# Masked cosine attention over a graph: the diagonal of a maximum on ScalarE, a new order up to the first values, two more wall tiles, and the tiny term added once by VectorE

## The chip, the cores and the metric

The kernel runs on all 8 cores of one Trainium2 chip. Every core has its own 512 rows of x and of the adjacency matrix, and all of y; nothing is exchanged between cores. The metric is the device time of the slowest core in microseconds (us). A core has TensorE (matmuls, into PSUM), VectorE, ScalarE, GpSimd, and SyncE, which issues the DMAs. The profile calls them PE, DVE, ACT, POOL and SP.

## The reference

```python
def _l2norm(v):
    n = jnp.sqrt(jnp.sum(v * v, axis=-1, keepdims=True))
    return v / jnp.maximum(n, 1e-8)

h = jnp.maximum(_layernorm(x, axis=-1), 0.0)          # x: 4096 x 128
cos = _l2norm(h) @ _l2norm(y).T                       # y: 4096 x 128
masked = cos + (1.0 - adj) * -1e10                    # adj: 4096 x 4096, 0 or 1
P = jax.nn.softmax(masked, axis=-1)
x = x + 0.5 * (P @ y) + 0.5 * h
```

## The kernel before

The 4096 rows of y are 32 tiles of 128. For each tile t the core computes a block of transposed scores, 128 rows of y by its 512 rows of x, then the weights exp(score) where adj is 1 and 0 elsewhere, and then the products of the weights with y, which it sums over the tiles. As a cosine is at most 1, no maximum is subtracted. A last column of ones in v gives the sum of the weights.

Operands are split in two f16 parts, hi and lo, so scores are three matmuls of 512 columns (L599, L602, L605), and values three matmuls for each of the four row tiles (L630, L632, L633). For tile t:

- TensorE: `score(t)` into one of five PSUM banks `scores`. For a tile in `WALL_TILES` a fourth matmul (L609) subtracts a large number wherever adj is 0. GpSimd makes its operand from adj (`absences`, L246).
- ScalarE: `exp_scores(t)` in place (L340).
- VectorE: `mask(t)` multiplies by adj (L462), except for wall tiles.
- ScalarE: `weights_hi(t)` (L351), then VectorE: `weights_lo(t)` (L469), w_lo for short.
- TensorE: the 12 value matmuls of t into the two banks `sums`.

y is read in batches of four tiles. For batch b GpSimd scales the rows to unit length (`y_scales`, a power, L226; `to_unit`, L235), TensorE transposes them into the bank `turned` (`turn(b)`, L641), ScalarE takes `y_hi(b)` (L331) and VectorE `y_lo(b)` (L428). The values operand v is y times a scale in two parts (`v_hi` on ScalarE, L334, `v_lo` on VectorE, L432). That scale comes from the largest squared row norm of y: first of tiles 0 to 15, later of all 32. VectorE's `y_bound` reduces within a partition (L438) and writes the result times an identity matrix, bounded from below (the diagonal, L440). A matmul with ones spreads it to all partitions (L680, L711), `y_max` reduces again (L445), and GpSimd's `scale` takes a power (L251). When tile 16 is reached, VectorE multiplies `sums` by the ratio of the two scales (`rescale`, L454). `y_floor` (L422) bounds the squared norms, group by group; `y_squares` (L325, L410) computes them.

A row without neighbours must give the mean of y, so a tiny constant times the sum of all rows of y is added: GpSimd sums y (`fold`, L241; `y_total`, L311), TensorE adds it by four matmuls (`add_tiny`, L646), two in each bank.

The order of each engine is written by hand. TensorE runs, for t from 0: score(t + 5), at t = 0, 4, 8, ... also turn(t/4 + 2), then the values of t. At t = 0 the values come first. `score(t)` waits for `weights_lo(t - 5)`, which frees its bank. VectorE and ScalarE run a loop over t with a lag of one: mask(t) and weights_lo(t - 1); exp_scores(t) and weights_hi(t - 1). Beside these stand the squares, floors, y_hi, y_lo, v_hi and v_lo, placed by s = t + 1: y_hi and y_lo of batch s/4 + 1 where s is a multiple of 4, v of the tiles s - 1 to s + 2 where s % 4 is 1. After the last tile VectorE finishes each half of the rows: reciprocal (L565), weight (L570), result (L576).

SP issues all loads in one queue: x, y's chunks (tiles 0 to 3, 4 to 7, 8 to 15, 16 to 23, 24 to 31) and adj, two tiles to a transfer of 512 KB.

Of the kernel before, what the change touches and what calls it, by code (L numbers as in the profile page):

```python
# [7 lines left out]
P = 128  # L8
# [5 lines left out]
MT = M // P  # L14
# [32 lines left out]
FLOOR_GROUPS = ((0, 4), (4, 8), (8, 12), (12, 16), (16, 20), (20, 24), (24, 28), (28, 32))  # L47
# [3 lines left out]
WALL_TILES = (8, 9, 10, 11, 12, 14, 15, 17, 18, 20, 22, 24, 26, 28, 30)  # L51
# [3 lines left out]
LATE_SQUARES = {4: (16, 18), 5: (18, 20), 6: (20, 22), 7: (22, 24), 8: (24, 26), 9: (26, 28), 10: (28, 30),  # L55
                11: (30, 32)}
FLOOR_STEPS = {6: 4, 8: 5, 10: 6, 12: 7}
BOUND_STEP = 13

DEV_STEPS = (22, 23)  # L60


def build(nc, x, y, adj_t, out):
# [3 lines left out]
    with ExitStack() as ctx:  # L67
# [12 lines left out]
        tiny = sb("tiny", [P, P])  # L80
        neg_half = sb("neg_half", [P, MT])
# [69 lines left out]
        ymax_step, ymax_spread, ymax_done, y_scale_done = (sem("ymax_step"), sem("ymax_spread"), sem("ymax_done"),  # L151
# [4 lines left out]
        folded, total_done = sem("folded"), sem("total_done")  # L156
        scores_ready, exp_ready, masked = sem("scores_ready"), sem("exp_ready"), sem("masked")
# [21 lines left out]
        def _(sp):  # L179
# [14 lines left out]
            load_y(3)  # L194
            load_adj(2)
            load_adj(3)
            load_y(4)
            for k in range(4, MT // ADJ_STEPS):
                load_adj(k)
# [9 lines left out]
        def _(pool):  # L209
# [55 lines left out]
            y_scales(4)  # L265
# [3 lines left out]
            absences(10)  # L269
            y_scales(5)  # L270
            to_unit(4)
            absences(11)
            absences(12)
            y_scales(6)
            to_unit(5)
            fold(0)
            absences(14)
            absences(15)
            y_scales(7)
            to_unit(6)  # L280
            absences(17)
            fold(1)
            absences(18)
            scale(1)
            y_scales(8)
# [35 lines left out]
        def _(act):  # L321
# [56 lines left out]

            exp_scores(0)
            exp_scores(1)  # L380
            exp_scores(2)
            y_hi(1)
            weights_hi(0)
            act.wait_ge(y_scale_done, 1)
            v_hi(0, 1)
            weights_hi(1)
            v_hi(1, BATCH)
            for t in range(LAG + 2, MT):
# [3 lines left out]
                if s in LATE_SQUARES:  # L392
                    y_squares(*LATE_SQUARES[s])
                if s in DEV_STEPS:
                    deviations(NT - 2 + DEV_STEPS.index(s))
                if s % BATCH == 0 and s // BATCH + 1 < BATCHES:
                    y_hi(s // BATCH + 1)
                if s % BATCH == 1:
                    if s - 1 == EARLY_TILES:
                        act.wait_ge(y_scale_done, 2)  # L400
                    v_hi(s - 1, s - 1 + BATCH)
            for t in range(MT - LAG, MT):
                weights_hi(t)

        @block.vector
        def _(dve):
# [28 lines left out]
            def y_bound(t1, step):  # L435

                squares_done(t1)
# [86 lines left out]
            for t in range(LAG + 2, MT):  # L524
                s = t - LAG + 2
                mask(t)
                if s == BOUND_STEP + 1:
                    y_max(turned, 1)
# [223 lines left out]
```

## Time and profile before

| | us |
|---|---|
| median of 3 runs (73.16 to 73.48) | 73.18 |
| the profiled execution | 73.06 |
| its span, slowest core (3) | 71.3 |
| spans of the 8 cores | 69.6 to 71.3 |
| busy: TensorE, VectorE, ScalarE, GpSimd | 59.8, 58.7, 51.9, 47.3 |

The page is of the slowest core. A line of the timeline gives start and duration in us, the engine, the line of the kernel, the operation, what it writes and reads, and in brackets how long the engine had been idle and what ended that. "x3" means that three like instructions are merged. An engine's start-to-start distance is shorter than the duration of one, because ends overlap with the next start.

### The profile page before, as it was taken

Reading aid. Unit: us, or ns where it says so; the run is one execution under the profiler, and the core shown is the slowest. Engines: PE = TensorE matmul, PEld = TensorE weight load, DVE = VectorE, ACT = ScalarE, POOL = GpSimd, SP = SyncE. Lnnn points to the kernel's source line nnn. Section 1 sums busy time; section 2 is a strip of 40 time slices with the busy share of each in tenths; the row PEclk is TensorE's granted clock in tenths of the full one; section 3 lists DMA queues with packets and bytes.
Section 4 is the critical chain, followed back from the end, with each engine's and each line's share of the span. In section 5 each row is a group of like instructions: output and inputs, shape, how many; then the busy total and the mean of one; then the engine's idle time right before and its main releaser. Section 6 shows DMA issues by size and latency. Waiting matters only on the chain.

```text
span 71.3 us, 1631 instructions; the slowest of 8 cores (69.6 to 71.3 us)
## 1 busy us (share of the span) xinstructions
PE 59.8 (84%) x559; PEld 40.6 (57%) x559; DVE 58.7 (82%) x140; ACT 51.9 (73%) x133; POOL 47.3 (66%) x63
## 2 busy tenths in 40 slices
PE   0079999995998699979994899999999999999800
PEld 0033544533674486658663577686777866799700
DVE  0075859989999999999999969599989999996550
ACT  5139479867799799995962699949799999972000
POOL 5803947488956099999997999999963999100000
PEclk9999999999999999999999999999999999999999
DMA  0979999899999999999820000000000000000022
GB/s 8 274 189 289 389 285 182 269 326 402 386 315 345 345 345 352 303 343 326 310 78 0 0 5 0 0 9 0 0 0 0 0 0 9 0 0 0 5 75 72
DMA packets 3464, 11.11 MB, mean 156 GB/s; under 512 B 384, under 2 KB 640, under 8 KB 3456
## 3 DMA queue, kind: packets, MB, share of 16 engines
q1 hardware_dynamic: 3456, 11.01, 47.7%
q8 instruction: 4, 0.07, 0.3%
q14 instruction: 4, 0.03, 0.2%
HBM read 10.75 MB, written 0.26 MB: 154 GB/s over the span
## 4 chain that ended last, share of the span: by engine, by line
PE 59%; DVE 24%; issue 7%; DMA 4%; ACT 1%; DVEq 1%
PE scores L599 7%; PE sums L632 7%; PE scores L652 7%; PE sums L633 7%; PE sums L630 7%; DVE w_lo L469 7%; PE scores L602 7%; PE scores L605 7%; DVE scores L462 5%; DVE v L432 5%; DMA x_sb<-x 4%; PE scores L609 3%; PE turned L641 3%; DVE squares_y L410 2%; DVE yt_lo L428 2%
## 5 line engine op out<-in xcount | busy, mean ns | idle before, releaser
L630 PE MATMUL sums<-v,w_hi 128*128 128x129 f16 x128 | 23.4, 220 | 0.8 <-DVE v L432 0.8
L632 PE MATMUL sums<-v,w_hi 128*128 128x128 f16 x128 | 23.4, 222 | 0.0
L633 PE MATMUL sums<-v,w_lo 128*128 128x129 f16 x128 | 23.4, 218 | 0.0
L351 ACT ACTIVATE w_hi<-scores 128x512 f16<-128x512 f32 x32 | 19.1, 597 | 4.5 <-DVE scores L462 4.3
L469 DVE SCALAR_TENSOR_TENSOR w_lo<-scores,w_hi 128x512 f16<-128x512 f32 x32 | 21.7, 680 | 0.5
L340 ACT ACTIVATE scores<-scores 128x512 f32<-128x512 f32 x32 | 19.0, 597 | 0.0
L599 PE MATMUL scores<-xt_hi,yt_hi 128*128 128x512 f16 x32 | 12.2, 380 | 2.8 <-DVE w_lo L469 2.6
L630 PEld LDWEIGHTS sums<-v,w_hi 128*128 128x128 f16 x128 | 12.4, 96 | 3.7 <-issue 1.2
L632 PEld LDWEIGHTS sums<-v,w_hi 128*128 128x128 f16 x128 | 12.4, 97 | 2.6
L633 PEld LDWEIGHTS sums<-v,w_lo 128*128 128x128 f16 x128 | 12.7, 99 | 0.0
L605 PE MATMUL scores<-xt_hi,yt_lo 128*128 128x512 f16 x32 | 12.1, 379 | 0.0
L602 PE MATMUL scores<-xt_lo,yt_hi 128*128 128x512 f16 x32 | 12.1, 379 | 0.0
L462 DVE TENSOR_TENSOR scores<-scores,adj 128x512 f32<-128x512 f32 x17 | 11.7, 687 | 0.2 <-ACT scores L340 0.2
L241 POOL TENSOR_TENSOR y_fold<-y_fold,y_sb 128x512 f32<-128x512 f32 x8 | 11.3, 1418 | 0.2
L226 POOL TENSOR_TENSOR unit_scale_y<-floored_y,neg_half 128x4 f32<-128x4 f32 (+1 forms) x9 | 8.6, 962 | 4.3 <-DVE floored_y L422 4.1
L246 POOL TENSOR_SCALAR absent<-adj 128x512 bf16<-128x512 f32 x15 | 9.7, 651 | 0.8 <-DMA adj<-adj_t 0.8
L432 DVE SCALAR_TENSOR_TENSOR v<-y_sb,y_scale,v 128x512 f16<-128x512 f32 (+2 forms) x9 | 9.5, 1061 | 0.0
L652 PE MATMUL scores<-warm 128*128 128x512 f16 x16 | 6.0, 535 | 4.0 <-DMA x_sb<-x 4.0
L235 POOL TENSOR_TENSOR unit_y<-y_sb,unit_scale_y 128x512 f32<-128x512 f32 (+1 forms) x8 | 8.6, 1072 | 0.5
L331 ACT CAST yt_hi<-turned 128x512 f16<-128x512 f32 x7 | 4.1, 585 | 3.3 <-PE turned L641 3.3
L334 ACT ACTIVATE v<-y_sb,y_scale 128x512 f16<-128x512 f32 (+2 forms) x9 | 6.1, 677 | 0.0
L652 PEld LDWEIGHTS scores<-warm 128*128 128x128 f16 x16 | 1.9, 126 | 6.9 <-issue 6.1
(80 smaller groups left out, 81.4 us busy)
## 6 DMA issues: line engine op xcount, KB each, us to landing
adj<-adj_t SPq DMA_DIRECT2D x16, 512.0 KB, 17.5
y_sb<-y SPq DMA_DIRECT2D x3, 512.0 KB, 11.0
y_sb<-y SPq DMA_DIRECT2D x2, 256.0 KB, 4.2
x_sb<-x SPq DMA_DIRECT2D x1, 256.0 KB, 3.1
out<-result SPq DMA_DIRECT2D x2, 128.0 KB, 2.0
```

The costliest lines, as they stand in the source:

```text
L340: act.activation(weights_of(t), scores[t % SLOTS][:], ACT.Exp, scale=1.0 / SCALE ** 2).then_inc(exp_ready, 1)
L351: act.activation(w_hi[:, t % W_SLOTS, :], weights_of(t), ACT.Copy, scale=PSCALE).then_inc(hi_ready, 1)
L432: dve.scalar_tensor_tensor(v[:, t0:t1, D + 1:VW], y_sb[:, t0:t1, :], scale_of(t0), v[:, t0:t1, 0:D], ALU.mult, ALU.subtract).then_inc(v_re ...
L462: dve.tensor_tensor(weights_of(t), weights_of(t), adj[:, t, :], ALU.mult).then_inc(masked, 1)
L469: dve.scalar_tensor_tensor(w_lo[:, t % W_SLOTS, :], weights_of(t), PSCALE, w_hi[:, t % W_SLOTS, :], ALU.mult, ALU.subtract).then_inc(lo_re ...
L599: pe.matmul(s[:], yt_hi[:, tile], xt_hi[:], start=True, stop=False)
L602: pe.matmul(s[:], yt_hi[:, tile], xt_lo[:], start=False, stop=False)
L605: last = pe.matmul(s[:], yt_lo[:, tile], xt_hi[:], start=False, stop=t not in WALL_TILES)
L630: pe.matmul(bank[:, o:o + ACC_W], hi, high, start=(t == 0 and j % PER_BANK == 0), stop=False, skip_group_check=True)
L632: pe.matmul(bank[:, o:o + D], hi, low, start=False, stop=False, skip_group_check=True)
L633: return pe.matmul(bank[:, o:o + ACC_W], lo, high, start=False, stop=(t == MT - 1), skip_group_check=True)
L652: pe.matmul(bank[:], warm[:, 0:P], warm[:], start=True, stop=True)
```

## The change

1. The diagonal of the maximum is computed by ScalarE (`y_diagonal`, a scaled copy of the identity), from the floored squares; `y_bound` has only the reduction, and reads `floored_y`.
2. The order up to the first values is another on TensorE (spread matmul ahead of turn(1), two warming matmuls removed), ScalarE and VectorE. The second maximum moves: diagonal in ScalarE's step 13, spread after the values of 12 (was 11), y_max in VectorE's step 14 (was 13), `turn(5)` at t = 14 (was 12).
3. Floor groups of 8 tiles in two places; late squares one step later.
4. SP issues adjacency for tiles 4 to 7 ahead of y's fourth chunk, and for tiles 8 to 11 ahead of the fifth.
5. Tiles 6 and 7 become wall tiles. GpSimd's list is reordered.
6. The tiny term: one matmul into `turned` in front of the values of 27, a copy by ScalarE in its step 28, two adds by VectorE into `sums` in its step 29, for which the values of 28 wait.

```diff
-FLOOR_GROUPS = ((0, 4), (4, 8), (8, 12), (12, 16), (16, 20), (20, 24), (24, 28), (28, 32))
+FLOOR_GROUPS = ((0, 4), (4, 8), (8, 16), (16, 20), (20, 24), (24, 32))
-WALL_TILES = (8, 9, 10, 11, 12, 14, 15, 17, 18, 20, 22, 24, 26, 28, 30)
+WALL_TILES = (6, 7, 8, 9, 10, 11, 12, 14, 15, 17, 18, 20, 22, 24, 26, 28, 30)
-LATE_SQUARES = {4: (16, 18), 5: (18, 20), 6: (20, 22), 7: (22, 24), 8: (24, 26), 9: (26, 28), 10: (28, 30),
-                11: (30, 32)}
-FLOOR_STEPS = {6: 4, 8: 5, 10: 6, 12: 7}
+LATE_SQUARES = {5: (16, 18), 6: (18, 20), 7: (20, 22), 8: (22, 24), 9: (24, 26), 10: (26, 28), 11: (28, 30),
+                12: (30, 32)}
+FLOOR_STEPS = {7: 3, 9: 4, 13: 5}
 BOUND_STEP = 13
+BOUND_TURN = 5
+TINY_TILE = MT - 4
...
             load_adj(1)
-            load_y(3)
             load_adj(2)
             load_adj(3)
+            load_y(3)
+            load_adj(4)
+            load_adj(5)
             load_y(4)
...
@@ GpSimd, after scale(0), y_scales(3), to_unit(2)
-            y_scales(4)
+            absences(6)
+            absences(7)
             to_unit(3)
             absences(8)
             absences(9)
             absences(10)
+            absences(11)
+            y_scales(4)
+            to_unit(4)
+            absences(12)
             y_scales(5)
-            to_unit(4)
-            absences(11)
-            absences(12)
-            y_scales(6)
             to_unit(5)
-            fold(0)
             absences(14)
             absences(15)
-            y_scales(7)
-            to_unit(6)
+            fold(0)
             absences(17)
             fold(1)
+            y_scales(6)
+            to_unit(6)
             absences(18)
             scale(1)
-            y_scales(8)
             absences(20)
...
@@ ScalarE
+            def y_diagonal(step):
+                act.wait_ge(ymax_reduced, step + 1)
+                act.activation(ymax_diag[:], ident[:], ACT.Copy, scale=ymax_p[:, 0:1]).then_inc(ymax_diagonal, 1)
             exp_scores(0)
+            act.wait_ge(consts_ready, 6)
+            y_diagonal(0)
             exp_scores(1)
-            exp_scores(2)
+            weights_hi(0)
             y_hi(1)
-            weights_hi(0)
             act.wait_ge(y_scale_done, 1)
             v_hi(0, 1)
+            exp_scores(2)
             weights_hi(1)
             v_hi(1, BATCH)
...
+                if s == BOUND_STEP + 1:
+                    y_diagonal(1)
...
+                if t == TINY_TILE:
+                    act.wait_ge(total_spread, 1)
+                    act.copy(tiny_row[:], turned[:, 0:ACC_W]).then_inc(tiny_row_done, 1)
...
@@ VectorE
-            def y_bound(t1, step):
-                squares_done(t1)
-                dve.tensor_reduce(ymax_p[:], sumsq_y[:, 0:t1], AX.X, ALU.max).then_inc(ymax_step, 1)
-                dve.wait_ge(ymax_step, 2 * step + 1)
-                dve.tensor_scalar(ymax_diag[:], ident[:], ymax_p[:, 0:1], Y_FLOOR, ALU.mult,
-                                  ALU.max).then_inc(ymax_step, 1)
+            def y_bound(t1):
+                dve.wait_ge(y_floored, [f1 >= t1 for _, f1 in FLOOR_GROUPS].index(True) + 1)
+                dve.tensor_reduce(ymax_p[:], floored_y[:, 0:t1], AX.X, ALU.max).then_inc(ymax_reduced, 1)
...
+            def add_tiny(i):
+                dve.wait_ge(tiny_row_done, 1)
+                if i == 0:
+                    dve.wait_ge(summed_late, 1)
+                else:
+                    dve.wait_ge(summed, TINY_TILE)
+                row_sums = sums[i][:, 0:PER_BANK * ACC_W].rearrange("p (j w) -> p j w", w=ACC_W)
+                dve.tensor_tensor(row_sums, row_sums, tiny_row[:].unsqueeze(1).to_broadcast([P, PER_BANK, ACC_W]),
+                                  ALU.add).then_inc(tiny_added, 1)
...
-            y_bound(EARLY_TILES, 0)
             y_floor(2)
+            y_bound(EARLY_TILES)
             mask(0)
             y_max(sums[0], 0)
+            mask(1)
+            weights_lo(0)
             y_lo(1)
-            weights_lo(0)
-            mask(1)
             v_lo(0, 1, 1)
-            y_floor(3)
+            weights_lo(1)
             mask(2)
-            weights_lo(1)
             v_lo(1, BATCH, 2)
             for t in range(LAG + 2, MT):
                 s = t - LAG + 2
                 mask(t)
-                if s == BOUND_STEP + 1:
+                weights_lo(t - LAG)
+                if s == BOUND_STEP + 2:
                     y_max(turned, 1)
-                weights_lo(t - LAG)
...
                 if s == BOUND_STEP:
-                    y_bound(MT, 1)
-                if s == BOUND_STEP + 2:
+                    y_bound(MT)
+                if s == BOUND_STEP + 4:
                     dve.wait_ge(y_scale_done, 2)
...
+                if t == TINY_TILE + 1:
+                    add_tiny(0)
+                    add_tiny(1)
...
@@ TensorE
             keep_warm(scores[3], 3)
+            pe.wait_ge(ymax_diagonal, 1)
+            pe.matmul(sums[0][:, 0:P], ones[:], ymax_diag[:], start=True, stop=True).then_inc(ymax_spread, 1)
             turn(1)
-            pe.wait_ge(ymax_step, 2)
-            pe.matmul(sums[0][:, 0:P], ones[:], ymax_diag[:], start=True, stop=True).then_inc(ymax_spread, 1)
             score(3)
             keep_warm(scores[4], 3)
             score(4)
-            keep_warm(turned, 2)
             for t in range(MT):
...
-                if t % BATCH == 0 and 2 < b < BATCHES:
-                    if t == BOUND_STEP - 1:
-                        pe.wait_ge(ymax_done, 2)
+                if t % BATCH == 0 and 2 < b < BATCHES and b != BOUND_TURN:
                     turn(b)
+                if t == BOUND_STEP + 1:
+                    pe.wait_ge(ymax_done, 2)
+                    turn(BOUND_TURN)
+                if t == TINY_TILE - 1:
+                    pe.wait_ge(total_done, 1)
+                    pe.wait_ge(y_split, BATCHES + 1)
+                    pe.matmul(turned[:, 0:ACC_W], tiny[:], y_total[:], start=True, stop=True).then_inc(total_spread, 1)
...
+                        if t == TINY_TILE and j % PER_BANK == 0:
+                            pe.wait_ge(tiny_added, j // PER_BANK + 1)
...
+                        if t == TINY_TILE - 1 and j == PER_BANK - 1:
+                            last.then_inc(summed_late, 1)
...
-                if t == BOUND_STEP - 2:
-                    pe.wait_ge(ymax_step, 4)
+                if t == BOUND_STEP - 1:
+                    pe.wait_ge(ymax_diagonal, 2)
                     pe.wait_ge(y_split, 6)
                     pe.matmul(turned[:, 0:P], ones[:], ymax_diag[:], start=True, stop=True).then_inc(ymax_spread, 1)
...
-                pe.wait_ge(total_done, 1)
-                for j in row_tiles:
-                    add_tiny(j)
```

## Rows read from the trace of the kernel before

**Rows 1.** The page: the span, and the busy time of the engines.

```profile
span 71.3 us, 1631 instructions; the slowest of 8 cores (69.6 to 71.3 us)
...
PE 59.8 (84%) x559; PEld 40.6 (57%) x559; DVE 58.7 (82%) x140; ACT 51.9 (73%) x133; POOL 47.3 (66%) x63
```

**Rows 2.** Table by stage: us, busy times, TensorE's granted clock, DMA share, GB/s.

```profile
20.00:25.00 5.00, 4.07 (x44) 2.69 (x42) 5.00 (x15) 4.58 (x14) 1.90 (x4) 1.00 1.01 344
...
35.00:40.00 5.00, 3.73 (x41) 2.50 (x39) 4.96 (x9) 3.08 (x7) 4.60 (x6) 1.00 0.13 52
...
45.00:50.00 5.00, 5.00 (x54) 3.66 (x52) 4.14 (x9) 3.99 (x9) 4.92 (x6) 1.00 0.01 3
```

**Rows 3.** VectorE's timeline: start, us, line, operation, out and in, idle before.

```profile
12.50 0.80 DVE L440 TENSOR_SCALAR ymax_diag<-ident,ymax_p 128x128 bf16<-128x128 f32 x1
...
16.38 0.81 DVE L432 SCALAR_TENSOR_TENSOR v<-y_sb,y_scale,v 128x128 f16<-128x128 f32 x1
...
18.90 0.68 DVE L462 TENSOR_TENSOR scores<-scores,adj 128x512 f32<-128x512 f32 x1
```

**Rows 4.** ScalarE's timeline, up to 14, same columns.

```profile
7.51 0.40 ACT L367 ACTIVATE unit_x<-relu,unit_scale_x 128x128 f32<-128x128 f32 x1 [0.48 <-POOL unit_scale_x L256]
...
12.07 1.56 ACT L340 ACTIVATE scores<-scores 128x512 f32<-128x512 f32 x3
```

**Rows 5.** TensorE's timeline, up to the first values.

```profile
13.76 0.22 PE L680 MATMUL sums<-ymax_diag,ones 128*128 128x128 bf16 x1
...
17.33 0.22 PE L630 MATMUL sums<-v,w_hi 128*128 128x129 f16 x1 [0.75 <-DVE v L432]
```

**Rows 6.** GpSimd's timeline, 14 to 22.5.

```profile
14.39 0.55 POOL L251 TENSOR_TENSOR y_scale<-ymax_all,neg_half 128x1 f32<-128x1 f32 x1 [1.17 <-DVE ymax_all L445]
14.90 1.02 POOL L226 TENSOR_TENSOR unit_scale_y<-floored_y,neg_half 128x4 f32<-128x4 f32 x1
...
20.65 1.88 POOL L246 TENSOR_SCALAR absent<-adj 128x512 bf16<-128x512 f32 x3 [0.77 <-DMA adj<-adj_t]
```

**Rows 7.** Timeline of all engines: two of VectorE's v, and a fold.

```profile
22.60 0.74 DVE L432 SCALAR_TENSOR_TENSOR v<-y_sb,y_scale,v 128x512 f16<-128x512 f32 x1
...
36.27 1.27 POOL L241 TENSOR_TENSOR y_fold<-y_fold,y_sb 128x512 f32<-128x512 f32 x1
36.30 1.79 DVE L432 SCALAR_TENSOR_TENSOR v<-y_sb,y_scale,v 128x512 f16<-128x512 f32 x1
```

**Rows 8.** TensorE's timeline, waits after the first values, and turn(5).

```profile
24.59 0.39 PE L599 MATMUL scores<-xt_hi,yt_hi 128*128 128x512 f16 x1 [0.63 <-DVE w_lo L469]
...
39.53 0.39 PE L599 MATMUL scores<-xt_hi,yt_hi 128*128 128x512 f16 x1 [1.27 <-DVE w_lo L469]
...
40.41 0.60 PE L641 MATMUL turned<-ident,unit_y 128*128 128x128 f32 x4
```

**Rows 9.** ScalarE and VectorE after turn(5), the timelines together.

```profile
41.05 0.59 ACT L331 CAST yt_hi<-turned 128x512 f16<-128x512 f32 x1 [0.72 <-PE turned L641]
...
41.66 0.69 DVE L428 TENSOR_TENSOR yt_lo<-turned,yt_hi 128x512 f16<-128x512 f32 x1 [0.61 <-ACT yt_hi L331]
...
42.87 0.68 DVE L469 SCALAR_TENSOR_TENSOR w_lo<-scores,w_hi 128x512 f16<-128x512 f32 x1
```

**Rows 10.** VectorE's timeline, the rescale and the end.

```profile
45.90 0.88 DVE L454 TENSOR_SCALAR sums<-sums,scale_ratio 128x256 f32<-128x256 f32 x2 [0.86 <-PE sums L633]
...
66.71 0.17 DVE L565 RECIPROCAL inverse<-sums 128x2 f32<-128x2 f32 x1 [1.31 <-PE sums L633]
...
67.45 0.16 DVE L565 RECIPROCAL inverse<-sums 128x2 f32<-128x2 f32 x1
```

**Rows 11.** ScalarE's timeline, exp(29).

```profile
60.57 0.61 ACT L340 ACTIVATE scores<-scores 128x512 f32<-128x512 f32 x1
```

**Rows 12.** TensorE's timeline, step 27's first matmul and the tiny term.

```profile
62.79 0.22 PE L630 MATMUL sums<-v,w_hi 128*128 128x129 f16 x1
...
65.20 0.66 PE L646 MATMUL sums<-y_total,tiny 128*128 128x129 f32 x4
```

More of the change, by code:

```diff
@@ L80, in build @@
         tiny = sb("tiny", [P, P])
+        tiny_row = sb("tiny_row", [P, ACC_W])
         neg_half = sb("neg_half", [P, MT])
@@ L150, in build @@
                                                      sem("y_split"))
-        ymax_step, ymax_spread, ymax_done, y_scale_done = (sem("ymax_step"), sem("ymax_spread"), sem("ymax_done"),
+        ymax_reduced, ymax_diagonal, ymax_spread, ymax_done, y_scale_done = (sem("ymax_reduced"), sem("ymax_diagonal"), sem("ymax_spread"), sem("ymax_done"),
                                                            sem("y_scale_done"))
@@ L156, in build @@
         folded, total_done = sem("folded"), sem("total_done")
+        total_spread, tiny_row_done = sem("total_spread"), sem("tiny_row_done")
+        summed_late, tiny_added = sem("summed_late"), sem("tiny_added")
         scores_ready, exp_ready, masked = sem("scores_ready"), sem("exp_ready"), sem("masked")
@@ L193, in _ @@
             load_adj(1)
-            load_y(3)
             load_adj(2)
             load_adj(3)
+            load_y(3)
+            load_adj(4)
+            load_adj(5)
             load_y(4)
-            for k in range(4, MT // ADJ_STEPS):
+            for k in range(6, MT // ADJ_STEPS):
                 load_adj(k)
@@ L642, in turn @@
                 last.then_inc(y_turned, 1)
-            def add_tiny(j):
-                bank, o = rows_sums(j)
-                pe.matmul(bank[:, o:o + ACC_W], tiny[:], y_total[:], start=False, stop=False, skip_group_check=True)
             def keep_warm(bank, count):
```

## The prediction

> **What bounds the kernel now.** I read three views in this order. First the page's busy shares and the table by stage [rows 1, 2]: no engine is busy for the whole span, so the bound has to be read stage by stage. VectorE is busy through the stretches up to 38 us, TensorE from about 40 to 67 us. Second the timelines up to the first value matmuls: they start at 17.33 us and waited for v [rows 5]. Third the places where TensorE sat idle after that: it waited for w_lo at 24.59 and, for 1.27 us, at 39.53 [rows 8]. So there are four stages: a chain up to the first values; VectorE until about 24.6; the two close together until 39.5; TensorE until 67.2, with a short tail on VectorE. I name a TensorE step by its tile: step t is score(t+5), then a turn where there is one, then the values of t. Step t's score needs w_lo(t), because it reuses that bank. From rows 8 a score with its wall takes 0.88 (39.53 to 40.41), one without it 0.22 less; a values block takes 0.69 (3.5 of them lie between 62.79 and 65.20 [rows 12]); a turn is 0.44. VectorE's operations on 512 columns follow each other at 0.60 (41.66 to 42.87 is two) [rows 9], ScalarE's at 0.5 (three in 1.56) [rows 4].
>
> **Diagonal and order up to the first values.** Now: VectorE's diagonal runs 12.50 to 13.30 and holds the engine for 0.72; the spread matmul runs at 13.76 behind turn(1), the scale at 14.39 [rows 3, 5, 6]. Changed: floor of tiles 8 to 16 at 12.30, the reduction over it 12.50 to 12.67 (the floor costs the chain the 0.2 that it puts ahead). ScalarE has finished its first exponential at about 12.6 and writes the diagonal. No row shows this form; the nearest is the scaled copy of 128 columns, 0.40 [rows 4], the far bound VectorE's 0.80 [rows 3]; I take 0.40, the same engine and width. That gives 13.1. The spread goes ahead of turn(1) and starts at 13.2, after the warming matmuls; maximum 13.46 to 13.75, scale done 14.4, so 0.5 earlier than now. Then VectorE goes on without a hole: mask(1) 13.7, w_lo(0) 14.3, y_lo(1) 14.9, v_lo(0) 15.5 to 15.8 (16.2 if it runs as long as the 0.81 of now). score(4) waits for y_lo(1), so it runs 15.65 to 16.3, and the first values start at 16.3, **1.0 earlier**. The two warming matmuls that go are in a hole.
>
> A rule speaks against this part. The Trainium skill, ScalarE: Activation LUTs, Rules for kernel authors, puts multiplications and maxima on VectorE as the faster engine; here the rows have 0.80 on VectorE and 0.40 on ScalarE. By the rule this part would give nothing, by the rows it takes 0.72 off VectorE.
>
> **VectorE's stage.** After v_lo(0), w_lo(1), mask(2) and v_lo(1..3), mask(3) starts at 17.75 instead of 18.90 [rows 3]. Then y_lo(2), mask(4), w_lo(3), one square, v_lo(4..7), mask(5), w_lo(4): six of 0.60, 0.2, and a v_lo. The v_lo is the uncertain one: 0.74 alone, 1.79 beside the fold that GpSimd starts at 36.27 [rows 7]; here two absences lie beside it, and I take 0.9. w_lo(4) ends near 23.1 against 24.54 now (the wait at 24.59, rows 8): **1.4 earlier**.
>
> **Walls of 6 and 7.** VectorE loses two masks, 1.2; TensorE gains two matmuls, 0.43, at steps 1 and 2. That costs nothing: with four values (2.75), four scores, three of them with wall (3.25), and a turn, 6.4 in all, it comes to step 4 at 22.7, ahead of w_lo(4). GpSimd gains two absences of 0.63 (three took 1.88 [rows 6]). These start at about 17.1, when to_unit(2) ends, and are ready at 17.7 and 18.3; TensorE needs them at 18.7 and 20.3. From w_lo(4) on TensorE is then the slower engine: steps 4 to 11 are 8 values (5.5), 6 scores with wall (5.2), those of 13 and 16 without (1.3), two turns (0.9), 12.9 in all, from 23.2 on, so values(11) end at 36.1 instead of 38.05 (**1.95 earlier**). VectorE has 2 masks less, no second diagonal (0.57) and two floors less, and w_lo(12) lands at 35.9 to 36.5 instead of 39.48. So the 1.27 idle of rows 8 goes too (0 to 0.4 of it may stay). Up to here the change has **gained about 3.1**.
>
> **Adjacency ahead of y's last chunks.** SP's queue is one stream and its bytes don't change. adj tiles 4 to 7 come one transfer of 512 KB earlier, tiles 16 to 23 of y two later, tiles 24 to 31 two later. One transfer takes 1.5 (at the 344 GB/s of rows 2). GpSimd waited until 20.65 for adj tiles 8 and 9 [rows 6]; that place in the queue is now that of tiles 10 and 11, so tiles 8 and 9 land at 19.1, y's chunk of 16 to 23 at 17.6, that of 24 to 31 at 22.1. The first users, the squares, move one step later, to about 19.7 and 26.9. Cost nothing; were y's chunk over 2.1 later than this, ScalarE would wait in step 4.
>
> **GpSimd's order.** A power on 4 columns takes 1.01 and on one 0.55 [rows 6], so on 8 about 1.6 (an estimate by that slope; 2.0 if each pair of calls saved nothing). to_unit(2) then ends at 17.05 to 17.5, turn(2) is wanted at 17.6. absences(18) is ready at 37.5 for a matmul at 38.3. Nothing waits.
>
> **turn(5) moved from step 12 to step 14.** It waits for the second maximum, whose spread matmul now comes after values(12), at 37.7; VectorE, which is early, idles for it, and it is done at 38.3. turn(5) starts at 39.9, after score(19). What hangs on it is in rows 8 and 9: turn 40.41, yt_hi 41.05, yt_lo 41.66, mask, w_lo(15) from 42.87 to 43.55, which is 3.14 in all. score(20) in step 15 needs this w_lo. Today three steps lie between. In the changed kernel only the turn and values(14) do, 0.44 + 0.69. TensorE therefore idles 3.14 + 0.05 - 1.13 = **2.06 in front of score(20)**. The three small operations on the scales and v_lo(16..19) then stand ahead of w_lo(16), which costs 0.2 more. The rescale follows as today. Sum at values(16): -1.95 - 1.27 + 2.06 + 0.2, **-1.0**. From there to step 27 TensorE is the bound as before [rows 2].
>
> **The tiny term.** Let T be the start of step 27 (values(27) start at 62.79 [rows 12]). It removes 2 x 0.50 of TensorE (65.20 to 65.70, two blocks). It adds one such matmul at T, 0.25, ending at T + 0.4, and then a wait that nobody has today: ScalarE copies the result in its step 28, in front of exp(29). Today exp(29) starts at 60.57 [rows 11], 2.2 ahead of T; in the changed kernel ScalarE stands until T + 0.45, and exp(29), w_hi(28), exp(30), and all that follows stand behind it. With a copy of 0.3: exp(29) T + 0.75, w_hi(28) done T + 1.86; VectorE mask(29) T + 1.4, w_lo(28) T + 2.0 to 2.6; the two adds, which no row shows; the rescale has the same place and width, 0.88 for two [rows 10], pitch 0.4 each (bounds 0.2 and 0.6, by the small and the 512-column rows); w_lo(29) T + 3.4, mask(31) T + 4.0, w_lo(30) T + 4.6, w_lo(31) after w_hi(31) T + 5.37 to 6.05. TensorE: values(28) T + 3.1, values(29) T + 4.1, values(30) T + 5.3, the first half of 31 T + 6.1 to 6.42, the last half at T + 7.1. Today the first half of 31 ends at 66.04 (65.70 + 0.34), T + 3.25. The second reciprocal came 1.41 after this (67.45 [rows 10]), at T + 4.66, since VectorE is busy with the first half's finish. The same 1.41 now gives T + 7.83. **The tail is 3.17 longer.**
>
> **Sum.** -1.0 + 3.2 = +2.2 on the profiled execution's 73.06 (span 71.3 and 1.8 around it; 0.12 below the median of the runs shown): **75.3 us**. Upstream I allow 0.6 either way, in the tail 0.5.
>
> **Rivals.**
> 1. ScalarE isn't ahead at step 28, so its wait is hidden: **faster**. Then the tail gives back two blocks less one matmul, but VectorE's finish of the first half keeps all but 0.25: 73.06 - 1.0 - 0.25 = 71.8. It decides once ScalarE comes to the copy at T or later. Against it: the 2.2 in rows 11, 12. Chance 0.07.
> 2. The stall in front of score(20) is covered: 75.3 - 2.06 = 73.2, no difference. It needs VectorE to take w_lo(15) ahead of y_lo(5), which its order forbids. 0.05.
> 3. The gain up to step 12 is eaten by the shared read path: the v_lo beside GpSimd take 1.79 and not 0.9 [rows 7], three of them, and the gain of 3.1 shrinks to 1.6: 76.8. For it: the long v of today. Against it: the places where GpSimd now does powers. 0.10. The Trainium skill, SBUF — State Buffer, Who interferes with whom, has it that a VectorE instruction with two SBUF inputs contends with GpSimd's reads; rows 7 agree.
> 4. TensorE's clock falls in the new idle times of 2.1, from 2.4 to 1.2 GHz: the last 1.5 tiles or so take 1.0 more, 76.3. Against it: after the 1.27 idle its score ran at full rate, with a granted clock of 1.00 in that stretch [rows 2, 8]. 0.06.
>
> **How the numbers follow.** The forecast has 0.72 and its own range 74.5 to 76.1. Rivals 3 and 4 lie above, the upper end takes most of them in: 76.8. Below, a tail with adds of 0.2 and an upstream gain of 1.6 gives 74.0; rivals 1 and 2 stay out. About 0.5% (0.37 us) can be told from no change here. Faster 0.07 (rival 1), same 0.05 (rival 2), slower 0.88.
>
> **What would show it.** First values at 16.3; mask(3) near 17.8; TensorE idle in front of score(20) of about 2, released by w_lo; ScalarE idle for over 2 ahead of its copy of 129 columns, released by TensorE; exp(29) after step 27 began; idle times of TensorE in front of the values of 28 to 31. If ScalarE doesn't wait there, the sign is wrong. If the idle ahead of score(20) is under 1, or the gain ahead of it is far from 3.1, the size is.

## Result: slower by 5.6%, and the profile after

| | before | after |
|---|---|---|
| median of 4 runs each, us | 73.28 (73.16 to 73.48) | **77.52** (76.55 to 77.77) |
| without the run of 77.77, us | | 77.34 (76.55 to 77.69) |
| ratio, 95% interval | | 1.056 (1.050 to 1.062) |
| profiled execution, us | 73.06 | 77.34 |
| its span on the slowest core, us | 71.3 (core 3) | 75.6 (core 0) |
| lowest mean clock of a core | 0.988 | 0.953 |

The forecast was 75.3 with a range of 74.0 to 76.8: the sign was right, the time lies above the range. The run of 77.77 counts as one in a slower state that some executions of any kernel here are in, and the ratio above and all medians, ranges and ratios below leave such runs out, so the changed kernel enters every difference with 77.34.

The page of the changed kernel, span and busy times, and the granted clock in 40 slices. Each engine lost share [rows 1]; new are the 7, 5, 8 and the 6, 5 in the clock's line:

```profile
span 75.6 us, 1618 instructions; the slowest of 8 cores (73.2 to 75.6 us)
...
PE 61.2 (81%) x553; PEld 41.5 (55%) x553; DVE 56.5 (75%) x136; ACT 52.9 (70%) x136; POOL 47.5 (63%) x63
...
PEclk9999999999999999999999975899999999996599
```

So the next view is span and clock of each core:

```profile
core 0: 75.6 us, clock 0.953
core 1: 75.2 us, clock 0.953
core 2: 74.4 us, clock 0.973
core 3: 73.2 us, clock 0.988
...
core 7: 74.5 us, clock 1.000
```

TensorE's timeline of core 0, the waits and what follows them (rows 8 and 12 are those of before):

```profile
16.63 0.22 PE L661 MATMUL sums<-v,w_hi 128*128 128x129 f16 x1
...
24.11 0.39 PE L630 MATMUL scores<-xt_hi,yt_hi 128*128 128x512 f16 x1 [0.87 <-DVE w_lo L498]
...
37.38 0.39 PE L630 MATMUL scores<-xt_hi,yt_hi 128*128 128x512 f16 x1 [0.25 <-DVE w_lo L498]
...
41.20 0.60 PE L672 MATMUL turned<-ident,unit_y 128*128 128x128 f32 x4
...
44.39 0.51 PE L630 MATMUL scores<-xt_hi,yt_hi 128*128 128x512 f16 x1 [1.91 <-DVE w_lo L498]
44.70 0.63 PE L633 MATMUL scores<-xt_lo,yt_hi 128*128 128x512 f16 x1
...
64.24 0.44 PE L723 MATMUL turned<-y_total,tiny 128*128 128x129 f32 x2
...
67.28 0.22 PE L661 MATMUL sums<-v,w_hi 128*128 128x129 f16 x1 [1.91 <-DVE sums L482]
```

The first values start a little earlier than at 17.33 [rows 5], the wait for w_lo(4) is still there, the one of 1.27 [rows 8] has shrunk to 0.25. Two waits of 1.91 are new: in front of score(20), released by w_lo(15), and in front of values(28), released by the adds. Behind the first the score's matmuls follow each other at about 0.43, where they did at 0.22.

The same timeline of all eight cores, reduced to marks (medians over the cores, us from each core's own start; before, then after):

| | first value | score(9) | score(17) | score(20) | score(21) | score(31) | last value ends |
|---|---|---|---|---|---|---|---|
| before | 17.06 | 24.32 | 39.37 | 44.26 | 45.81 | 61.30 | 67.25 |
| after | 16.73 | 24.21 | 37.48 | 44.50 | 46.56 | 61.87 | 70.77 |
| after, stretch by stretch against before | -0.33 | +0.22 | -1.78 | +2.13 | +0.51 | -0.18 | +2.95 |

score(9) is the first score that waits for w_lo(4), score(17) the one that waits for w_lo(12). The last row is the difference of the stretches that end at the mark.

### The profile page after: what moved, and what is told of

It is laid out like the page before. It is cut to its first block, busy times and chain, and to the rows that moved or that the text cites. A ratio compares the mean times of both kernels' runs of the same rounds, so it can differ in the third digit from the quotient of the medians.

```text
span 75.6 us, 1618 instructions; the slowest of 8 cores (73.2 to 75.6 us)
## 1 busy us (share of the span) xinstructions
PE 61.2 (81%) x553; PEld 41.5 (55%) x553; DVE 56.5 (75%) x136; ACT 52.9 (70%) x136; POOL 47.5 (63%) x63
## 4 chain that ended last, share of the span: by engine, by line
PE 39%; DVE 20%; ACT 16%; DMA 11%; issue 8%; SPq 2%; DVEq 1%; ACTq 0%
DMA y_sb<-y 11%; PE sums L661 7%; PE sums L663 6%; PE sums L664 6%; ACT scores L349 5%; DVE scores L491 5%; PE scores L630 5%; ACT w_hi L360 5%; PE scores L633 5%; PE scores L636 5%; DVE w_lo L498 4%; PE scores L640 3%; DVE v L453 3%; DVE squares_y L431 2%; ACT squares_y L334 2%
## 5 line engine op out<-in xcount | busy, mean ns | idle before, releaser
L661 PE MATMUL sums<-v,w_hi 128*128 128x129 f16 x128 | 25.3, 229 | 1.9 <-DVE sums L482 1.9
L663 PE MATMUL sums<-v,w_hi 128*128 128x128 f16 x128 | 25.4, 231 | 0.0
L664 PE MATMUL sums<-v,w_lo 128*128 128x129 f16 x128 | 25.3, 229 | 0.0
L661 PEld LDWEIGHTS sums<-v,w_hi 128*128 128x128 f16 x128 | 13.0, 101 | 5.4 <-DVE w_lo L498 2.6
L663 PEld LDWEIGHTS sums<-v,w_hi 128*128 128x128 f16 x128 | 13.1, 102 | 2.8 <-issue 0.3
L491 DVE TENSOR_TENSOR scores<-scores,adj 128x512 f32<-128x512 f32 x15 | 10.4, 690 | 3.0 <-ACT scores L349 3.0
L255 POOL TENSOR_SCALAR absent<-adj 128x512 bf16<-128x512 f32 x17 | 11.2, 668 | 0.0
L235 POOL TENSOR_TENSOR unit_scale_y<-floored_y,neg_half 128x4 f32<-128x4 f32 (+2 forms) x7 | 8.1, 1177 | 4.3 <-DVE floored_y L443 4.2
L453 DVE SCALAR_TENSOR_TENSOR v<-y_sb,y_scale,v 128x512 f16<-128x512 f32 (+2 forms) x9 | 7.2, 798 | 0.0
L640 PE MATMUL scores<-absent,wall 128*128 128x512 bf16 x17 | 6.7, 394 | 0.0
L449 DVE TENSOR_TENSOR yt_lo<-turned,yt_hi 128x512 f16<-128x512 f32 x7 | 4.8, 684 | 2.4 <-ACT yt_hi L340 2.4
## 6 DMA issues: line engine op xcount, KB each, us to landing
adj<-adj_t SPq DMA_DIRECT2D x16, 512.0 KB, 17.5
```

What stands on the lines that cost most here:

```text
L255: pool.tensor_scalar(absent[:, i, :], adj[:, t, :], -1.0, 1.0, ALU.add, ALU.mult).then_inc(absent_done, 1)
L491: dve.tensor_tensor(weights_of(t), weights_of(t), adj[:, t, :], ALU.mult).then_inc(masked, 1)
L661: pe.matmul(bank[:, o:o + ACC_W], hi, high, start=(t == 0 and j % PER_BANK == 0), stop=False, skip_group_check=True)
L663: pe.matmul(bank[:, o:o + D], hi, low, start=False, stop=False, skip_group_check=True)
L664: return pe.matmul(bank[:, o:o + ACC_W], lo, high, start=False, stop=(t == MT - 1), skip_group_check=True)
```

## Experiments: the two new waits

Each time is compared with runs of the kernel before on the same chip. **turn(5) back** and **tiny term back** each undo one of the two, **both back** undoes both. In the first and third ScalarE's second diagonal stands ahead of v_hi in its step 12.

```diff
# turn(5) back (the second maximum goes back by one step on ScalarE, VectorE and TensorE)
-                if t % BATCH == 0 and 2 < b < BATCHES and b != BOUND_TURN:
+                if t % BATCH == 0 and 2 < b < BATCHES:
+                    if b == BOUND_TURN:
+                        pe.wait_ge(ymax_done, 2)
                     turn(b)
-                if t == BOUND_STEP + 1:
-                    pe.wait_ge(ymax_done, 2)
-                    turn(BOUND_TURN)
# tiny term back (four matmuls behind values(30); ScalarE's copy and VectorE's adds go)
+                pe.wait_ge(total_done, 1)
+                for j in row_tiles:
+                    add_tiny(j)
                 values_ready(MT - 1)
```

> The changed kernel with the second maximum and turn(5) where they were: diagonal in ScalarE's step 12, spread matmul after values(11), y_max in VectorE's step 13, turn(5) in TensorE's step 12. Theory A (the wait in front of score(20), 1.9 us, and the slower clock behind it on some cores, 1.4 us): both go, 77.5 falls to 74.0 to 75.2, TensorE has no idle time over 0.5 us between the first values and step 27, and the granted clock stays at 1.00 up to there. Theory B (the wait only takes the place of one that comes anyway, as VectorE or GpSimd is late there): over 76.5.

> The changed kernel with the tiny term as it was, four matmuls of TensorE at the end, no copy by ScalarE, no adds by VectorE. Theory A (ScalarE standing for 2.8 us in front of exp(29) makes the tail 3.2 us longer): 74.0 to 74.6, from step 27's start to the second reciprocal 4.7 us instead of 7.9. Theory B (the tail is long because the clock is low there, and the copy is only one of several waits): over 75.5.

> Both undone, the rest of the change kept. Theory A: the two are all of the loss, and what is left is the gain up to step 12, 2 to 3 us: 70.3 to 71.5. Theory B (the gain ahead of step 12 is lost again in the second half, where TensorE is the bound): 72.8 to 73.6, as before the change.

Measured: turn(5) back 75.85 (75.72 to 75.91), ratio 1.038 (1.034 to 1.042), above the expectation. Tiny term back **74.39** (74.02 to 74.54), ratio 1.017 (1.009 to 1.025), as expected: the last values end 5.94 behind score(31) as in the kernel before, and the wait of 1.91 in front of score(20) is still there. Both back **73.23** (72.97 to 73.95, 10 runs), ratio 1.002 (0.998 to 1.006), 2 above the expectation.

The misses have one cause; in "turn(5) back" the clock is added to it (0.72 from 66 to 72 us on its slowest core). Both back, core 7, the timelines of ScalarE, VectorE and TensorE, a line of each:

```profile
35.93 0.40 ACT L391 ACTIVATE ymax_diag<-ident,ymax_p 128x128 bf16<-128x128 f32 x1 [1.87 <-DVE ymax_p L456]
...
36.98 0.75 DVE L450 SCALAR_TENSOR_TENSOR v<-y_sb,y_scale,v 128x512 f16<-128x512 f32 x1 [1.09 <-ACT v L343]
...
38.99 0.39 PE L624 MATMUL scores<-xt_hi,yt_hi 128*128 128x512 f16 x1 [1.37 <-DVE w_lo L495]
```

The diagonal needs the second maximum, ScalarE stood 1.87 for it, v_hi stood behind it, VectorE waited 1.09 for v_hi and TensorE 1.37 for w_lo: my edit had made a wait of its own, so these two kernels can't price what they leave. The next pair mends it.

**Diagonal behind v_hi.** "Clean" is both back with ScalarE's diagonal one place later.

```diff
# against "both back"
-                if s == BOUND_STEP:
-                    y_diagonal(1)
 ...
                     v_hi(s - 1, s - 1 + BATCH)
+                if s == BOUND_STEP:
+                    y_diagonal(1)
```

> Both undone as in e3, but ScalarE's second diagonal stands behind v_hi(12..15) in its step 12, not ahead of it. In e3 ScalarE stood 1.87 us for the reduction there, v_hi(12..15) came late, VectorE idled 1.09 and TensorE 1.37 in front of score(17). Theory (this wait was the experiment's own, and hid the gain of the rest of the change): 71.9 to 72.4, score(17) about 1.1 earlier counted from the first values. Rival (VectorE is late there in any case): 72.9 to 73.3.

Measured **72.37** (72.05 to 72.61, 6 runs), ratio 0.987 (0.984 to 0.989). So everything in the change but the later turn(5) with its second maximum and the tiny term gains 1.0. "Tiny term back" differs from it by turn(5) and its second maximum: 74.39 - 72.37 = **2.0 for turn(5)** (2.2 by the ratios, as the two ran on different chips). score(17) to score(20) takes 4.89 here and 7.0 there. Where clean still waits, core 0, TensorE:

```profile
38.09 0.39 PE L624 MATMUL scores<-xt_hi,yt_hi 128*128 128x512 f16 x1 [0.58 <-DVE w_lo L495]
...
51.36 0.39 PE L624 MATMUL scores<-xt_hi,yt_hi 128*128 128x512 f16 x1 [0.46 <-DVE w_lo L495]
```

**The tiny term's matmul three steps earlier.** Which of the tail's parts costs: ScalarE that stands, or VectorE's adds?

```diff
# against the changed kernel
-                if t == TINY_TILE - 1:
+                if t == TINY_TILE - 4:
                     pe.wait_ge(total_done, 1)
```

> The changed kernel with the tiny matmul three steps earlier, in front of the values of 24. ScalarE then finds its input ready in step 28 and stands for nothing; its copy, VectorE's two adds and TensorE's wait for them stay. Theory (the 2.8 us that ScalarE stands are nearly all of the tail's loss): 74.7 to 75.4 against 77.5 and against the 74.5 of e2. Rival (the two adds and their wait are the loss): over 76.3.

Measured **74.76** (74.41 to 75.41), ratio 1.021 (1.016 to 1.026), 2.6 below the changed kernel. Core 0, the timelines of ScalarE, VectorE, TensorE:

```profile
60.69 0.27 ACT L422 COPY tiny_row<-turned 128x129 f32<-128x129 f32 x1
...
63.95 0.78 DVE L482 TENSOR_TENSOR sums<-sums,tiny_row 128x258 f32<-128x258 f32 x2 [1.16 <-PE sums L664]
...
64.53 0.22 PE L661 MATMUL sums<-v,w_hi 128*128 128x129 f16 x1 [0.35 <-DVE sums L482]
66.57 0.23 PE L661 MATMUL sums<-v,w_hi 128*128 128x129 f16 x1 [0.33 <-DVE w_lo L498]
67.34 0.23 PE L661 MATMUL sums<-v,w_hi 128*128 128x129 f16 x1 [0.25 <-DVE w_lo L498]
```

The copy waits for nothing; in the changed kernel it is the line below, core 0's ScalarE, with exp(29) behind it:

```profile
64.72 0.27 ACT L422 COPY tiny_row<-turned 128x129 f32<-128x129 f32 x1 [2.78 <-PE turned L723]
64.88 0.59 ACT L349 ACTIVATE scores<-scores 128x512 f32<-128x512 f32 x1
```

The whole tail costs 77.34 - 74.39 = 2.9, so ScalarE's standing makes 2.6 of it and the adds, with the three short waits left behind them, about 0.4. These prices are differences between whole kernels and hold what the clock does in each, which the next experiments take apart. By the marks of cores whose clock held, score(25) to the last value takes 15.0 in the kernel before, 15.9 here and 17.5 in the changed kernel: 1.6 for ScalarE's standing and 0.8 for what is left.

## Experiments: the clock

The marks hold one more thing. From score(20) to score(21) cores 0 and 1 take 2.88 and 2.73, the other six 1.79; from score(31) to the end cores 3, 5 and 7 take 8.37 to 8.38, the other five 8.9 to 9.3. The granted clock says why. Table by stretch, core 0, behind either wait (us, busy times of PE, PEld, DVE, ACT, POOL, granted clock, DMA share, GB/s):

```profile
43.00:44.00 1.00, 0.00 (x0) 0.00 (x0) 1.00 (x3) 1.00 (x3) 1.00 (x2) 1.00 0.03 8
44.00:45.00 1.00, 0.61 (x2) 0.26 (x3) 0.97 (x5) 1.00 (x4) 0.92 (x2) 0.77 0.00 0
45.00:46.00 1.00, 1.00 (x4) 0.33 (x3) 1.00 (x2) 1.00 (x4) 1.00 (x1) 0.50 0.00 0
...
66.00:72.00 6.00, 4.72 (x48) 4.08 (x48) 4.70 (x11) 2.59 (x5) 0.00 (x0) 0.72 0.00 0
```

And core 3 in the same stretches, with a wait as long:

```profile
44.00:48.00 4.00, 3.79 (x37) 2.71 (x38) 3.96 (x11) 3.55 (x8) 3.92 (x4) 1.00 0.01 4
66.00:72.00 6.00, 3.03 (x45) 2.35 (x41) 4.09 (x12) 0.92 (x2) 0.00 (x0) 0.96 0.09 30
```

0.50 is 1.2 GHz, 1.00 is 2.4. Ahead of the fall TensorE had stood for 1.91. To price it I put matmuls on zeros into unused columns of a bank into the idle times: they lengthen no wait, as long as they end before w_lo or the adds do (score(17) to score(20) stays at 7.01).

```diff
# against the changed kernel; "fill first wait" has only the first of the two
+                if t == BOUND_STEP + 2:
+                    fill(sums[0], 18)
                 if 0 < t < MT - AHEAD:
                     score(t + AHEAD)
 ...
+                if t == TINY_TILE:
+                    fill(scores[(TINY_TILE - 1) % SLOTS], 18)
```

> The changed kernel with 18 matmuls of zeros, 252 columns each (about 1.9 us), in each of the two waits: in front of score(20), and in front of the values of 28. They need nothing that the kernel waits for, and add zero. Clock theory (the engine's idle time is what lowers its clock, at a cost of up to 1.4 us behind the first wait and 0.5 in the tail): granted clock 1.00 on all cores, the cores' spans within about 1 us of each other, 75.4 to 76.2. Rival (the clock falls for another reason, or its fall costs nothing as VectorE is the bound there): 77.2 to 77.8.

> The changed kernel with the 18 matmuls of zeros only in front of score(20). Clock theory: 1.00 there on all cores, while the clock can still fall in the tail; 76.3 to 77.0, between e4's 76.1 and 77.5. If the clock behind the first wait doesn't matter: 77.2 to 77.7.

Measured: both waits filled **76.14** (75.81 to 76.54), ratio 1.043 (1.036 to 1.049). The first alone **76.31** (76.28 to 76.41), ratio 1.043 (1.038 to 1.049). Both times are as expected; the spans with both filled lie 1.5 apart (73.0 to 74.5), where I had said about 1. On all eight cores of that execution score(20) to score(21) takes 1.80 and score(31) to the end 8.38. Both filled, core 0, table by stretch:

```profile
44.00:48.00 4.00, 3.87 (x33) 2.64 (x33) 3.97 (x10) 3.77 (x8) 3.92 (x5) 1.00 0.00 0
62.00:70.00 8.00, 7.42 (x96) 6.17 (x94) 4.50 (x9) 3.87 (x8) 0.00 (x0) 1.00 0.00 0
```

The first wait alone filled, core 0:

```profile
44.00:48.00 4.00, 3.92 (x37) 2.66 (x35) 3.96 (x11) 3.54 (x8) 3.92 (x4) 1.00 0.02 4
66.00:72.00 6.00, 4.51 (x48) 4.37 (x48) 4.68 (x14) 1.57 (x3) 0.00 (x0) 0.72 0.00 1
```

The clock costs 77.34 - 76.14 = **1.2**: 1.0 of it goes with the first wait. In the tail it stays low here and the kernel is only 0.2 from the one with both filled, which lies inside the spread of the runs; on a core that falls there the tail takes 0.5 to 0.9 longer (8.9 to 9.3 against 8.4), and why so little of it reaches the kernel's time is open. The executions of the changed kernel agree: in those of 77.34 and 77.69 the slowest core has a mean clock of 0.953, in the one of 76.55 no core is below 0.970. The fall is not certain. "Tiny term back" has the first wait, as long, and in its profile every core shows 1.00 at 44 to 48 (the lowest mean clock of a core in that execution is 0.991, against 0.953 here). That kernel differs from the changed one only some 20 us later, and in "the tiny term's matmul three steps earlier", which has the wait too, one core of eight fell (2.88 from score(20) to score(21)), so the instructions around the wait don't settle whether a core falls. What does is left open.

## Experiments: what the gain ahead of score(17) is made of

All of these start from clean (72.37).

**Walls of 6 and 7 back to VectorE's masks.**

```diff
-WALL_TILES = (6, 7, 8, 9, 10, 11, 12, 14, 15, 17, 18, 20, 22, 24, 26, 28, 30)
+WALL_TILES = (8, 9, 10, 11, 12, 14, 15, 17, 18, 20, 22, 24, 26, 28, 30)
 ...
-            absences(6)
-            absences(7)
```

> e5 with tiles 6 and 7 masked by VectorE again, and without GpSimd's two operations for them. If VectorE's time up to step 9 bounds this stage, two masks of 0.6 come back: 0.5 to 1.2 us slower than e5 (TensorE would have been only 0.4 to 0.9 behind). If it doesn't, within 0.3 of e5.

Measured **71.79** (71.38 to 71.92), ratio 0.978 (0.975 to 0.982): 0.6 faster, where I expected slower or no difference. The walls do what they should at the head: first value to score(9) takes 7.47 with them and 7.82 without. score(9) to score(17) gives back 0.2 (13.65 and 13.47), and clean's wait of 0.46 at 51.36 (above), where a v_lo runs 1.86 beside two folds, isn't in this kernel's profile: in clean three of eight cores have it (score(21) to score(25) takes 6.8 there and 6.2 on the others), and these three end last; here all eight take 6.2. So the gain at the head doesn't reach the end; that the other way round is 0.6 better is measured, why it is so much I can only argue, by these waits.

**SP's queue in its old order.**

```diff
-            load_adj(2)
-            load_adj(3)
-            load_y(3)
-            load_adj(4)
-            load_adj(5)
-            load_y(4)
+            load_y(3)
+            load_adj(2)
+            load_adj(3)
+            load_y(4)
```

> e5 with SP's order of before (y's last two chunks earlier). Prediction's view: the order costs and gives nothing, within 0.3 of e5. Rival: GpSimd's absences come late, TensorE waits for the wall of 8 or 9, up to 0.8 us slower.

Measured 72.46 (71.87 to 72.54), ratio 0.987 (0.983 to 0.990): no difference to clean, as expected.

**The reduction ahead of the floor.** In the changed kernel the floor of eight columns lies ahead of the reduction. Core 0, VectorE, then clean's, core 0:

```profile
11.99 0.81 DVE L443 TENSOR_SCALAR floored_y<-sumsq_y 128x8 f32<-128x8 f32 x1
12.84 0.17 DVE L459 TENSOR_REDUCE ymax_p<-floored_y 128x1 f32<-128x16 f32 x1
```

```profile
12.19 0.94 DVE L440 TENSOR_SCALAR floored_y<-sumsq_y 128x8 f32<-128x8 f32 x1
```

It took 0.81 and 0.94, not 0.2. GpSimd's to_unit(1) runs beside it (core 0):

```profile
11.58 1.20 POOL L244 TENSOR_TENSOR unit_y<-y_sb,unit_scale_y 128x512 f32<-128x512 f32 x1
```

The two end together, at 12.78 and 12.80, and they do so on seven cores, where the floor takes 0.81 to 0.94. On core 7 the squares came late, to_unit(1) was over at 12.83, and the same floor stood alone:

```profile
13.30 0.17 DVE L443 TENSOR_SCALAR floored_y<-sumsq_y 128x8 f32<-128x8 f32 x1
```

The edit lets the reduction read the squares themselves, with one more column that holds the least value, and puts the floor behind mask(0):

```diff
-        sumsq_y = sb("sumsq_y", [P, MT])
+        sumsq_all = sb("sumsq_all", [P, MT + 1])
+        sumsq_y = sumsq_all[:, 1:MT + 1]
 ...
-                dve.tensor_reduce(ymax_p[:], floored_y[:, 0:t1], AX.X, ALU.max).then_inc(ymax_reduced, 1)
+                squares_done(t1)
+                dve.tensor_reduce(ymax_p[:], sumsq_all[:, 0:t1 + 1], AX.X, ALU.max).then_inc(ymax_reduced, 1)
 ...
-            y_floor(2)
             y_bound(EARLY_TILES)
             mask(0)
+            y_floor(2)
```

> e5 with the reduction ahead of the floor: the least value lies in a column beside the squares, so the reduction takes it in, and floor(8..15) moves behind mask(0). In the changed kernel this floor took 0.81 to 0.94 us beside GpSimd's to_unit(1), where I had put 0.16, and held up ScalarE's diagonal. Theory (this is why the first values came only 0.3 earlier instead of 1.0): diagonal 0.6 to 0.8 earlier, first values 0.4 to 0.7 earlier, 71.8 to 72.2. Rival (the next wait, y_hi(1) and y_lo(1) behind turn(1), takes over at once): first values the same, 72.2 to 72.5.

Measured **71.16** (70.61 to 71.32), ratio 0.971 (0.966 to 0.976), 1.2 below clean and below what I expected. VectorE, core 3:

```profile
13.11 0.17 DVE L460 TENSOR_REDUCE ymax_p<-sumsq_all 128x1 f32<-128x17 f32 x1
...
13.82 0.16 DVE L443 TENSOR_SCALAR floored_y<-sumsq_all 128x8 f32<-128x8 f32 x1
```

The same floor now takes 0.16. On this core to_unit meets a square ahead of it instead (0.95 for one), so the contention hasn't gone everywhere. From the last squares to the first values it is 3.9 (core 3, 12.98 to 16.90), 4.9 in clean (core 0, 12.09 to 16.95) and 5.1 in the kernel before (core 3, 12.20 to 17.33), in the middle of the cores 4.0, 4.9 and 5.1; the first value comes at 15.96 in the middle of the cores, against 16.91. Here the head's gain does reach the end.

**Seven of GpSimd's eight folds left out.**

```diff
+                if b < 7:
+                    return
-                pool.wait_ge(folded, b + 1)
+                pool.wait_ge(folded, 1)
                 pool.tensor_tensor(y_fold[:], y_fold[:], batch(y_sb, b), ALU.add).then_inc(folded, 1)
```

> e5 with seven of GpSimd's eight folds left out, so the tiny term is of one batch of y only. Theory (VectorE's operations with a second SBUF read stand while a fold reads): no v over 1.1 us, the waits for w_lo at score(17) and score(25) (0.6 and 0.46) shrink, 71.4 to 72.1. Rival (the folds cost nothing, VectorE makes it up): 72.2 to 72.5.

Measured **71.56** (71.43 to 71.73), ratio 0.978 (0.974 to 0.982), 0.8 below clean. The wait of 0.58 at score(17) is gone (score(13) to score(17) 6.26, 7.01 in clean), and one of 0.55 at score(21) has come, behind a v_lo of 1.79 that runs beside the fold that is left; it gives back 0.7 (score(20) to score(21) 2.26, 1.55 in clean). What reaches the end is that no core has clean's wait at score(25). GpSimd is also early without the folds, so the 0.8 is not the price of the shared reads alone. The floor of the last eight columns, core 0, in clean and then in this kernel:

```profile
34.96 0.61 DVE L440 TENSOR_SCALAR floored_y<-sumsq_y 128x8 f32<-128x8 f32 x1
```

```profile
34.45 0.16 DVE L442 TENSOR_SCALAR floored_y<-sumsq_y 128x8 f32<-128x8 f32 x1
```

In clean it takes 0.61 on the seven cores where a fold had started ahead of it, and 0.16 on core 6, where it started 0.01 ahead of the fold.

**Put together**: clean, walls of 6 and 7 back, the reduction first, and fold(1) behind absences(20).

```diff
# against "walls of 6 and 7 back", beside the edit of "the reduction ahead of the floor"
             absences(17)
-            fold(1)
             y_scales(6)
 ...
             absences(20)
+            fold(1)
             fold(2)
```

> e7 with e6's edit, and fold(1) behind absences(20) so that it isn't beside v of 12 to 15 (1.62 us there in e7, 0.74 in e5). If both work: 70.9 to 71.6. If the gains overlap with TensorE's own pace: 71.6 to 71.9, like e7.

Measured **71.15** (71.03 to 71.27, 6 runs), ratio 0.972 (0.969 to 0.976). It beats the kernel before by 2.0 and the changed one by 6.2, but not "the reduction ahead of the floor" alone (71.16): the gains don't add. score(13) to score(17) gains 0.75 on clean here (6.26), and score(20) to score(21) loses 0.96 (2.51, with a wait of 0.80 for w_lo on core 0).

## Why the prediction missed

**The step that failed is the sum: it has no term for the clock, and its gain up to score(17) rests on a floor of 0.2.** The runs showed 1.2 for the first, and 1.9 gained instead of 3.1. Each error is about 1.2, and either alone would have left the time inside the range: with both waits filled it is 76.14, and 77.34 less the 1.2 missing at the head is as much.

**The clock.** Rival 4 had 0.06, a price of 1.0, and its place in the tail only. It came earlier too, behind the wait at score(20), where TensorE is the bound and 16 matmuls (a score with its wall and a block of values) follow at once at half rate; 77.34 - 76.14 = 1.2 is the price of both. The evidence against it was one wait of 1.27 with a clock of 1.00 [rows 2, 8]; both new waits were forecast more than half as long again, so that row didn't reach them. The Trainium skill, TensorE: Matmul & The Clock Gate, Part 1: The HAM clock gate, has the same two levels, 1.2 and 2.4 GHz; the rows of core 0 agree, at 0.50 and 1.00. And the kernel's time is that of its slowest core: two cores in eight were enough, with spans of 75.6 and 75.2 against 73.2 of core 3.

**The gain ahead of score(17) was 1.9, not 3.1,** and all that is missing is missing ahead of score(9). First values: 0.3 earlier, not 1.0. The scaled copy on ScalarE took 0.40 as priced (core 0):

```profile
13.11 0.40 ACT L391 ACTIVATE ymax_diag<-ident,ymax_p 128x128 bf16<-128x128 f32 x1 [0.73 <-DVE ymax_p L459]
```

What failed is the sentence "the floor costs the chain the 0.2 that it puts ahead". I had taken 0.2 from floors that run alone. In the kernel before, the diagonal of 0.80 stood in the same place and ended with a to_unit too (13.30, and 13.22), so VectorE lost there to the floor about what it had won from the diagonal, and the 0.80 is no price of a diagonal alone. After that w_lo(4) was to be 1.4 earlier and was 0.1: v_lo(1..3) took 0.95 (0.60 in the kernel before) and v_lo(4..7) 1.08, where I took 0.9, both beside GpSimd's absences. That is rival 3's mechanism, in three instructions at the head and not in the later v_lo, and the 1.9 is nearer to its 1.6 than to 3.1. The moved floor of 0.16, and core 7's of 0.17, show it for the first of them; for the two v_lo it is read from the timelines alone. From score(9) to score(17) the steps held: 1.8 gained, where the working had 1.7, and 0.25 of the wait left, within its "0 to 0.4".

**turn(5): right.** Predicted 2.06 idle in front of score(20) and 0.2 for w_lo(16); measured 1.91, and 1.79 against 1.54 from score(20) to score(21) on the cores without a fall of the clock. The price in the runs is 2.0. VectorE on core 0 shows the chain that I had put at 3.14 (turn at 41.20, w_lo(15) done at 44.34):

```profile
42.45 0.69 DVE L449 TENSOR_TENSOR yt_lo<-turned,yt_hi 128x512 f16<-128x512 f32 x1 [2.37 <-ACT yt_hi L340]
43.06 0.69 DVE L491 TENSOR_TENSOR scores<-scores,adj 128x512 f32<-128x512 f32 x1
43.66 0.68 DVE L498 SCALAR_TENSOR_TENSOR w_lo<-scores,w_hi 128x512 f16<-128x512 f32 x1
```

**The tiny term: the mechanism right, the size 0.6 too large** where the clock held. ScalarE stood 2.78, exp(29) began T + 0.64 (predicted T + 0.75), values(28) at T + 3.04 (T + 3.1). The second reciprocal was to come at T + 7.83. Core 3, full clock, T = 62.58:

```profile
65.05 0.76 DVE L482 TENSOR_TENSOR sums<-sums,tiny_row 128x258 f32<-128x258 f32 x2
...
69.06 0.17 DVE L596 RECIPROCAL inverse<-sums 128x2 f32<-128x2 f32 x1 [0.71 <-PE sums L664]
...
69.80 0.16 DVE L596 RECIPROCAL inverse<-sums 128x2 f32<-128x2 f32 x1
```

T + 7.22. Two terms were too large. w_lo(31) was done at T + 5.78, not 6.05, so the first half of 31 ran from T + 5.83 (68.41) to T + 6.17, not to 6.42. And "the same 1.41" from there to the second reciprocal was 1.05; between the two reciprocals it is 0.74, as in rows 10. Core 0 came to T + 7.89 with its low clock: right by the number, for another reason.

**The sum by marks**, on cores without a fall: -1.9 (predicted -3.1), +2.4 (predicted 2.3, up to score(21)), -0.2 (0), and 2.4 from score(31) to the last value (3.2 for the whole tail): +2.7, where the working had +2.2; with both waits filled the runs gave +2.9. With the clock's 1.2 the marks give +3.9; measured is 4.1. Two errors, 1.2 at the head and 0.8 in the tail, had opposite signs, so that 75.3 lay as near as it did to the 76.14 of full clock was in part luck; the clock had nothing to cancel it.

**Adjacency ahead of y's chunks**: nothing, as said. **Walls of 6 and 7**: "VectorE loses two masks" was right at the head (0.3 from first value to score(9)), but clean without these walls is 0.6 faster, so "that costs nothing" failed there. The changed kernel itself has no wait at score(25) (6.2 on the cores at full clock), and what its walls cost it no run shows.

## What to carry to other kernels

When a step is moved closer to its consumer, add up the chain from it to the consumer and the work that is left between them: this gave both new waits to within 0.2 us, ahead of any run. Then ask of each new idle time of TensorE whether the profile has one as long that left the clock alone; if not, half rate in what follows belongs in the sum's own range, since one core that falls sets the time. Price a small operation by what GpSimd does beside it in its new place, not by its size: the floors of 0.61 to 0.94 ended with the GpSimd instruction that had started ahead of them.

## What the runs showed that I had not expected

- An operation of VectorE on eight columns, which reads one tensor only, costs 0.16 alone and 0.61, 0.81 or 0.94 beside a fold or a to_unit of GpSimd that started ahead of it. One on a single column, scale_ratio, took 1.30 in "both back" (core 7) beside two folds, and 0.16 in the kernel before:

```profile
43.12 1.30 DVE L565 TENSOR_TENSOR scale_ratio<-y_scale,y_rscale 128x1 f32<-128x1 f32 x1
```

- After one and the same wait of 1.91, two of eight cores fell to 1.2 GHz in the profiled execution and six did not; in two other kernels with this wait, one and none.
- Two adds of 258 columns took 0.76 together; the nearest row had 0.88 for two of 256 [rows 10].
